# Query products ahead of key transposes in three batches, output rows ahead of the low part in the tail

### What is the reference?

```python
Q = phi(h @ Wq); K = phi(h @ Wk); V = h @ Wv          # phi = elu + 1, 16 heads of 64
S = cumsum(K V^T over time); z = cumsum(K over time)
out = (Q S) / maximum(Q z, 1e-6)
x = x + out @ Wo
```

### What was edited?

In batch 0 (all steps), in step 0 of batch 1 and in step 1 of the last batch the query product of the next pair stands ahead of the key transposes, and ScalarE's exponentials ahead of its copy in the same way (q_first). In batch 0 turn_out stands ahead of project_k. In batches 0 and 1 the transposes xn_T, ScalarE's copies of them and the low half move from step 6 to step 7. Several norm pieces and the high and low parts of Wo and Wf1 move between steps. In the tail VectorE does normalise_out between the two operations of the low part. normalise_out divides first and bounds the reciprocal by a minimum, in two operations of 128x256, instead of bounding the denominator and multiplying in one of 128x512. The declarations are left out below.

```diff
@@ -255,6 +255,10 @@
 
         def half(i):
             return slice(i * HEAD, (i + 1) * HEAD)
+
+        def q_first(turn, p):
+
+            return turn.attn == 0 or (p == 0 and turn.late is None) or (p == 1 and turn.front is None)
 
         def turned_to(p):
             return pr_k if p in (NP - 4, NP - 3) else ks
@@ -715,6 +719,8 @@
 
                 if p == 0 and turn.late is not None:
                     mlp_down(turn, range(NC - 1, NC))
+                elif p == 7 and turn.front is not None and turn.late is None:
+                    turn_rows(turn, "xn_T", "ln1", turn.front)
                 elif p == ffn1_slot(turn) and turn.front is not None:
                     sign_ffn(turn, "ffn1")
                 elif 2 <= p <= 4 and turn.back is not None:
@@ -735,7 +741,7 @@
 
                 if p == ffn1_slot(turn) - 1 and turn.front is not None:
                     turn_rows(turn, "ffn1_T", "ffn1", turn.front)
-                elif p == 6 and turn.front is not None:
+                elif p == 6 and turn.front is not None and turn.late is not None:
                     turn_rows(turn, "xn_T", "ln1", turn.front)
 
             def iteration(turn):
@@ -751,18 +757,20 @@
                     scores_first = p == 0 and turn.late is None
                     if sign_first:
                         slot_a(turn, p)
-                    if scores_first:
+                    if p + 1 < NP and q_first(turn, p):
                         project_q(b, p + 1)
                     if p + 1 < NP:
                         turn_k(b, p + 1)
                     if not sign_first:
                         slot_a(turn, p)
-                    if p + 1 < NP and not scores_first:
+                    if p + 1 < NP and not q_first(turn, p):
                         project_q(b, p + 1)
+                    if p >= 2 and b == 0:
+                        turn_out(b, p - 2)
                     if p + 2 < NP and not scores_first:
                         project_k(b, p + 2)
                     slot_of_passes(turn, p)
-                    if p >= 2:
+                    if p >= 2 and b > 0:
                         turn_out(b, p - 2)
                     slot_b(turn, p)
                     if p > 0:
@@ -1044,7 +1052,12 @@
                     exp_k(b, 1)
                 first_state(b, 0)
                 for p in range(NP):
-                    if p + 1 < NP:
+                    if p == 7 and not late:
+                        attention_input(turn)
+                    if p + 1 < NP and q_first(turn, p):
+                        exp_q(b, p + 1)
+                        copy_k_rows(b, p + 1)
+                    elif p + 1 < NP:
                         copy_k_rows(b, p + 1)
                         exp_q(b, p + 1)
                     if p == ffn1_slot(turn) - 1 and a is not None:
@@ -1055,18 +1068,18 @@
                         copy_out(b, p - 2)
                     if p == 5 and late:
                         copy_from_mx(turn, "ffn2_T", uT)
-                    if p == 6 and a is not None:
+                    if p == 6 and a is not None and late:
                         attention_input(turn)
                     if p == 4 and turn.back is not None:
                         copy_from_mx(turn, "wo", yT)
-                    if p == 3 and b == 0:
+                    if p == 1 and b == 0:
+                        act.wait_ge(back_w_loaded, 16 * 3)
                         act.activation(wo_hi[:], wo_raw[:], ACT.Copy).then_inc(wo_hi_set, 1)
                     if p == 5 and b == 0:
                         act.wait_ge(signT_set, 1)
                         act.activation(minus_half_signT[:], half_signT[:], ACT.Copy, scale=-1.0) \
                             .then_inc(minus_signT_set, 1)
-                    if p == 2 and b == 0:
-                        act.wait_ge(back_w_loaded, 16 * 3)
+                    if p == 3 and b == 0:
                         act.activation(wf1_hi[:], wf1_raw, ACT.Copy).then_inc(wf1_hi_set, 1)
                     if p + 1 < NP:
                         first_state(b, p + 1)
@@ -1188,14 +1201,13 @@
 
                 n = b * NP + (p + 1)
                 dve.wait_ge(av_filled, n)
-                dve.tensor_scalar(den[:], av_rows[:, :, :, HEAD], EPS_DEN, None, ALU.max).then_inc(den_max_set, 1)
-                dve.wait_ge(den_max_set, n)
-                dve.reciprocal(rden[:], den[:]).then_inc(rden_set, 1)
+                dve.reciprocal(rden[:], av_rows[:, :, :, HEAD]).then_inc(rden_set, 1)
                 dve.wait_ge(rden_set, n)
-                dve.tensor_tensor(o_rows[:].rearrange("p c (e j) -> p e c j", e=2), av_rows[:, :, :, 0:HEAD],
-                                  rden[:].unsqueeze(3).to_broadcast([P, 2, NC, HEAD]), ALU.mult) \
-                    .then_inc(out_rows_set, 1)
-
+                for e in range(2):
+                    last = dve.scalar_tensor_tensor(
+                        o_rows[:, :, e * HEAD:(e + 1) * HEAD], rden[:, e, :].unsqueeze(2).to_broadcast([P, NC, HEAD]),
+                        1.0 / EPS_DEN, av_rows[:, e, :, 0:HEAD], ALU.min, ALU.mult)
+                last.then_inc(out_rows_set, 1)
             def first_ffn_sum(turn):
                 a = turn.front
                 dve.wait_ge(mx_filled, turn.mx("ffn1"))
@@ -1290,25 +1302,25 @@
                     elif p == 5 and c is not None:
                         attention_residual(turn)
                         ln2_statistics(turn)
-                    elif p == 5 and b == 0:
-                        normalise("ln1", a + 2, x1_all[:, a % KEPT, :], rows["ln1"])
                     elif p == 7 and late is not None:
                         last_ffn(turn)
 
-                    if p + 1 < NP:
-                        phi(b, p + 1, "q")
                     mask_first = p == 0 and late is None
                     if mask_first:
                         mask(b, p)
+                    if p + 1 < NP:
+                        phi(b, p + 1, "q")
+                    if p == 1 and b == 0:
+                        normalise("ffn1", a + 2, x_rows, rows["ffn1"])
                     if p + 2 < NP:
                         phi(b, p + 2, "k")
                     if p >= NP - 2:
                         normalise_out(b, p - 1)
-                    if p == 4 and b == 0:
+                    if p == 2 and b == 0:
                         dve.wait_ge(wo_hi_set, 1)
                         dve.tensor_tensor(wo_lo[:], wo_raw[:], wo_hi[:].bitcast(F32), ALU.subtract) \
                             .then_inc(wo_lo_set, 1)
-                    elif p == 4 and b == 1:
+                    elif p == 2 and b == 1:
                         dve.wait_ge(wf1_hi_set, 1)
                         dve.tensor_tensor(wf1_lo[:], wf1_raw, wf1_hi[:].bitcast(F32), ALU.subtract) \
                             .then_inc(wf1_lo_set, 1)
@@ -1324,19 +1336,17 @@
                     if p == 0 and b == 0:
                         dve.wait_ge(x_loaded, a * 48)
                         statistics("ffn1", a + 2, x_rows)
-                    elif p == 1 and b == 0:
-                        normalise("ffn1", a + 2, x_rows, rows["ffn1"])
                     elif p == ffn1_slot(turn) and a is not None:
                         first_ffn_statistics(turn)
-                    elif p == 2 and b == 0:
+                    elif p == 1 and b == 0:
                         normalise("in", b + 2, x1_all[:, b % KEPT, :], y0_all[:, b % KEPT, :])
                     elif p == 2 and late is not None:
                         mlp_residual_statistics(turn)
-                    elif p == 3 and a is not None:
+                    elif p == (3 if b > 0 else 4) and a is not None:
                         normalise("ln1", a + 2, x1_all[:, a % KEPT, :], rows["ln1"])
                     elif p == 5 and c is not None:
                         normalise("ln2", c + 1, y1, rows["ln2"])
-                    elif p == 6 and a is not None:
+                    elif p == (7 if late is None else 6) and a is not None:
                         low_half(turn)
 
 
@@ -1387,8 +1397,11 @@
             for turn in turns:
                 iteration(turn)
 
-            mlp_low_half(tail)
+            dve.wait_ge(u_hi_set, B - 1)
+            dve.tensor_scalar(uT[:], mx[:], gb[:, 2:3], gb[:, 3:4], ALU.mult, ALU.add).then_inc(mx_drained, 1)
             normalise_out(B - 1, NP - 1)
+            dve.wait_ge(mx_drained, tail.mx("mlp_T"))
+            dve.tensor_tensor(u_lo[:], uT[:], u_hi[:].bitcast(F32), ALU.subtract).then_inc(u_lo_set, 1)
             for g in range(2):
                 dve.wait_ge(tail_oT_hi_set, g + 1)
                 dve.wait_ge(tail_oT_set, g + 1)
```

More of the change, by code:

```diff
@@ L157, in macaron_kernel @@
         tail_rows = {"ln2": kT[:, 1, :], "ffn2": kT[:, 0, :]}
-        den, rden = sb("den", [P, 2, NC]), sb("rden", [P, 2, NC])
+        rden = sb("rden", [P, 2, NC])
         o_rows = sb("o_rows", [P, NC, P])
@@ L237, in macaron_kernel @@
         half_filled = sem("half_filled")
```

(2 more changed lines are left out.)

### What did one profiled run look like?

How to read it: one execution, slowest core, us unless ns; L and a number is a source line. 1 busy time by engine, 2 the same in 40 slices (tenths; PEclk the granted TensorE clock), 3 DMA queues, 4 the chain that set the end, 5 groups by cost and what they waited for, 6 DMA issues and landing times.

```text
span 525.1 us, 19242 instructions
## 1 busy us (share of the span) xinstructions
PE 504.4 (96%) x8294; PEld 419.7 (80%) x8294; DVE 404.2 (77%) x1105; ACT 328.5 (63%) x655; POOL 156.7 (30%) x177
## 2 busy tenths in 40 slices
PE   5989899989999999999999999999999999999996
PEld 5668677878888878888888888888888887788876
DVE  5779788787688886897778976788768885678754
ACT  4657666667556676566746775567755667567452
POOL 5004330343133430433305322143403342033322
PEclk9989999999999999999999999999999999999999
DMA  7100000000000000000000000000100000000101
GB/s 221 26 3 22 4 2 23 2 2 3 2 22 2 2 22 11 14 4 23 1 21 3 3 22 1 22 2 4 22 1 2 3 17 6 3 2 2 24 1 40
DMA packets 11906, 8.10 MB, mean 15 GB/s; under 512 B 1456, under 2 KB 11312, under 8 KB 11824
## 3 DMA queue, kind: packets, MB, share of 16 engines
q1 hardware_dynamic: 10992, 6.49, 4.6%
q10 hardware_dynamic: 832, 0.39, 0.3%
HBM read 4.79 MB, written 2.10 MB: 13 GB/s over the span
## 4 chain that ended last, share of the span: by engine, by line
PE 63%; DVE 19%; ACT 11%; issue 4%; POOL 1%; DMA 0%; DVEq 0%; ACTq 0%
PE pr_k L514 6%; PE sc L663 6%; DVE probs L1182 6%; PE pr_q L514 5%; PE avs L681 5%; PE avs L700 4%; PE mx L497 4%; PE pr_k L627 3%; PE mx L466 3%; PE ks L644 3%; PE mx L468 2%; PE mx L467 2%; PE sc L514 2%; PE avs L514 2%; PE avs L689 2%
## 5 line engine op out<-in xcount | busy, mean ns | idle before, releaser
L371 POOL TENSOR_TENSOR oT_lo<-oT,oT_hi 128x512 fp32r<-128x512 f32 x63 | 81.5, 1294 | 155.7 <-ACT oT L1009 155.6
L1182 DVE TENSOR_TENSOR probs<-sc,causal 128x512 f32<-128x512 f32 x128 | 82.2, 684 | 7.9 <-PE sc L663 7.7
L1166 DVE SCALAR_TENSOR_TENSOR kT<-e_k,r_k 128x512 f32<-128x512 f32 x64 | 44.2, 690 | 27.1 <-ACT r_k L977 27.1
L1166 DVE SCALAR_TENSOR_TENSOR qT<-e_q,r_q 128x512 f32<-128x512 f32 x64 | 44.4, 693 | 20.3 <-ACT r_q L984 19.2
L983 ACT ACTIVATE e_q<-pr_q 128x512 f32<-128x512 f32 x64 | 38.3, 599 | 34.2 <-PE pr_q L514 34.2
L663 PE MATMUL sc<-qT,kT 64*64 64x128 f32 (+1 forms) x2048 | 55.5, 247 | 0.0
L995 ACT ACTIVATE k_rows<-pr_k 128x384 f32<-128x384 f32 x64 | 31.5, 492 | 31.0 <-PE pr_k L627 31.0
L663 PEld LDWEIGHTS sc<-qT,kT 64*64 64x64 f32 x2048 | 49.5, 135 | 1.5 <-issue 1.5
L976 ACT ACTIVATE e_k<-pr_k 128x512 f32<-128x512 f32 x64 | 38.5, 601 | 18.0 <-PE pr_k L514 18.0
L1195 DVE TENSOR_TENSOR o_rows<-avs,rden 128x512 f32<-128x512 f32 x64 | 44.3, 692 | 2.2
L700 PE MATMUL avs<-v_aug,probs 128*64 128x65 f32 x1024 | 43.9, 228 | 0.0
(11 more groups left out here) (240 smaller groups left out, 1249.0 us busy)
## 6 DMA issues: line engine op xcount, KB each, us to landing
x_in<-in_L_attn_x SPq DMA_DIRECT2D x15, 64.0 KB, 2.6
x_in<-in_L_attn_x SPq DMA_DIRECT2D x7, 128.0 KB, 2.1
out<-x SPq DMA_DIRECT2D x7, 128.0 KB, 1.8
out<-x SPq DMA_DIRECT2D x14, 64.0 KB, 2.1
w_raw<-in_L_attn_Wv SPq DMA_DIRECT2D x1, 512.0 KB, 4.0
w_raw<-in_L_attn_Wk SPq DMA_DIRECT2D x1, 512.0 KB, 4.7
w_raw<-in_L_attn_Wq SPq DMA_DIRECT2D x1, 512.0 KB, 5.5
wo_raw<-in_L_attn_Wo SPq DMA_DIRECT2D x1, 512.0 KB, 6.9
```

The source lines that it names most:

```text
L371: pool.tensor_tensor(oT_lo[:, p, :], oT[:, p % 2, :], oT_hi[:, p, :].bitcast(F32), ALU.subtract) \
L1166: dve.scalar_tensor_tensor(to[:, p % 3, :], e[:], 1.0, r[:], ALU.min, ALU.add).then_inc(phi_set, 1)
L1182: dve.tensor_tensor(probs[:, p % 2, e, :, :].rearrange("p (n m) t -> p n m t", n=2), sc[e][:].rearrange("p (n m t) -> p n m t", n=2, t=P), ...
```

### How fast was the old version?

| what | value |
|---|---|
| time, median of 3 runs | 526.81 us (526.07 to 526.94) |
| profiled execution, own time | 526.9 us |
| span of the profile | 525.1 us |
| TensorE (PE) busy | 504.4 us, 96% of the span |
| VectorE (DVE) busy | 404.2 us, 77% |
| ScalarE (ACT) busy | 328.5 us, 63% |
| granted TensorE clock, mean | 0.996 of full speed |
| TensorE busy in 20 to 30, 30 to 40, 60 to 70 us | 8.14, 9.07, 9.03 of 10 us |
| TensorE busy in 200 to 300, 300 to 400 us | 99.47, 99.48 of 100 us |
| granted clock in 20 to 30, 30 to 40 us | 0.95, 0.88 |

### What was expected?

TensorE was taken to set the time: 526.8 us, less 2.1 of removed waits, plus 3.2 of new waiting in batch 0 and 0.5 in the last batch, gave 528.4 us, range 525.2 to 530.6.

### Faster or slower?

New time over old: 1.0204, so slower.

The changed kernel takes 537.08 us, median of 4 runs (536.93 to 537.59), against 526.44 us for the kernel before in the same call: ratio 1.0204, 95% interval 1.0188 to 1.0220, so 10.6 us slower. The forecast was 528.4 us with a range up to 530.6; the direction holds, the size does not. The profiled execution took 537.15 us itself, its span is 535.4 us.

The account below looks back on a forecast made before the run.

Parts of the forecast that it names:

- The transposes xn_T fill the wait at the end of batches 0 and 1: Ends of batches 0 and 1: four transposes fill the 0.97 us wait and its like, about 0.5 us gained each.
- The copy of the keys behind the exponential pair, and the output transposes waiting for the states: Batch 0: project_k waits for the later key copy, output transposes for VectorE's states; 0.8 us new waiting in five steps.
- less 0.8 us as wo_lo moves: Batch 0: wo_lo moves from one step to another, taking some 0.8 us off the new waiting, leaving 3.2 us.
- In the last batch the query product fills the wait for kT, and the copy then costs 0.5 us net: Last batch: the 0.86 us wait is filled, but project_k stands behind pair and copy; about 0.5 us lost net.
- The tail saves 0.40 us: Tail: output rows no longer stand behind the low part, so the 0.40 us wait goes.
- The minimum saves 0.1 us per pair: Division by minimum: about 0.1 us less latency per head pair, counting only where TensorE waits for it.
- What the change removes: Waits for kT, at the ends of batches 0 and 1 and in the tail: together some 2.1 us gained.
- 0.7 us of the wait for kT filled by the query product: Batch 0: the 1.86 us wait for kT filled in part by three query passes of about 0.23 us each.

### Why was the prediction wrong?

The prediction said slower, and it was; it gave 528.4 us, and the kernel took 537.08. The main cause of the measured loss is the place of one VectorE operation. The change moves the transposes xn_T of the next batch, and with them the low half xn_lo, from step 6 to step 7 in batches 0 and 1. In step 7 xn_lo stands behind the division and the masks, and the division waits for TensorE's last products. So TensorE waits 3.05 and 2.94 us for xn_lo at the ends of the two batches, and then runs its next products in part at the lower clock; with the waits filled by idle transposes, the clock stayed up and the kernel took 2.6 us less. With xn_lo moved ahead of the division, its inputs being there by then, the changed kernel took 528.66 us: 8.4 us of the loss are this alone. With the move to step 7 as the only change the kernel before took 533.84 us instead of 526.69. The second cause is the new order of query products, key transposes, key copies and output transposes: with it put back the changed kernel took 530.57 us, 6.5 us less.

- **The transposes xn_T fill the wait at the end of batches 0 and 1, about 0.5 us gained each time.** This step failed. The wait itself shrank as said, from 0.97 to 0.25 us. But only TensorE's list was followed there. The transposes are the head of a chain, transposes, two ScalarE copies, xn_lo, first key product, and its tail went through VectorE's list behind work that is not ready until TensorE is. 1.0 us of gain was forecast and 4.4 and 3.9 us were added at the two ends, of which about 0.5 us each are the transposes themselves, which left step 6. The filling itself works where the low half does not stand behind: with both causes of loss taken away batch 1 took 0.8 us less than before, a middle batch 0.2 us less, so about 0.6 us are gained there, an estimate, as other pieces moved in batch 1 too.
- **The copy of the keys behind the exponential pair, and the output transposes waiting for the states, cost 0.8 us in each of five steps of batch 0, less 0.8 us as wo_lo moves.** The mechanism was right and the size too small. Beside the changed kernel with the orders put back, these five steps of batch 0 (2 to 6) are 1.9, 1.2, 1.3, 1.3 and 0.6 us longer, 6.2 us together where 4.0 were forecast; the gain by wo_lo came as said, 1.0 us. From the project_k of step 4 to that of step 5 it took 6.23 us, against 4.97 in the kernel before. With only the copy put ahead of the pair such a step took 5.74 us: 0.77 us remain with TensorE's order, and ScalarE's order adds 0.49 us. So one 0.8 us stood for two costs that add up. The first of the five has a wait of 1.92 us for the states and the slow clock behind it (0.60 from 36 to 40 us), and this wait was not in the sum at all. On VectorE the norm of the next batch, moved ahead of the masks, waits there 1.25 us for GpSimd; but with the orders put back and the norm left where it is TensorE waits only 0.39 us, and 1.55 us with ScalarE's order alone put back, so it takes TensorE's new order to make the wait. In step 0 of batches 0 and 1 TensorE had the query product first already, and only ScalarE's order is new.
- **In the last batch the query product fills the wait for kT, and the copy then costs 0.5 us net.** This held: 0.86 us of waiting became 1.05 us, and the step ended 0.5 us later against the kernel before.
- **The tail saves 0.40 us.** This held: the transposes of the output rows follow TensorE's products with no wait. The last stretch, from step 2 of the last batch to the end, is 0.8 us shorter, 0.2 us of it up to step 7.
- **The minimum saves 0.1 us per pair, and only where TensorE waits.** Reciprocal to last output row took 0.99 us in a middle batch (314.18 to 315.17), where denominator bound to last output row took 1.13 us (303.04 to 304.17). Each middle batch became 0.22 us shorter (62.04 to 61.82 us from one to the next), and the shortening lies between steps 6 and 7. The list of waits has none there, but the output transposes of step 6 start 0.52 us after the last query product before (299.37 to 299.89 us) and 0.27 us after it in the changed kernel (310.74 to 311.01). The division is the only part of the change that acts in these batches, and with the move to step 7 as the only change they stayed as long as before (62.05 us), so the division is the cause. The 1.1 us over batches 2 to 6 were left out of the sum, which took TensorE to have nothing to gain there.
- **What the change removes was put at 2.1 us, with 0.7 us of the wait for kT filled by the query product.** With the low half early and the orders of before, the kernel took 521.66 us, 5.1 us less than the kernel before. Of that 2.2 us were forecast: 1.0 for xn_T, 0.4 for the tail and 0.8 for wo_lo. Missed were the middle batches and the start: up to step 2 batch 0 is 1.7 us ahead, where the wait of 1.86 us for kT became 1.40 us and the clock, 0.57 behind it from 29 to 33 us in the profile before, stayed at 1.00; 0.5 us of that are lost again in the next step. Which of the moved pieces shortened this wait was not separated.

The changed kernel with only the low half moved forward took 528.66 us, close to the 528.4 us that were forecast. That is a coincidence of two errors: the new orders, forecast to cost 3.8 us (4.0 in batch 0 and 0.5 in the last batch, less 0.7 for the filled wait), cost 6.5, and the rest of the change, forecast to gain 2.2 us, gained 5.1.

The Trainium skill, "Perfetto Trace Analysis", section Optimization Strategy, says to find the gaps of the bound engine, to see which instruction updates the semaphore it waits on, and to make those dependencies start sooner. The runs bear it out: moving xn_lo by 3.1 us (71.93 to 68.79 us) closed a gap of 3.05 us that the list of waits gives no releaser for.

### What carries over to other kernels?

When a piece of work is moved to fill a wait, follow it to its last consumer through the list of every engine on the way: here the wait that it filled was 1 us, and the one that its last link made was 3 us, for all that stood ahead of that link. Put an operation whose inputs are ready ahead of one that waits for the bound engine; on an engine that works in order, the idle time in front of a wait (1.47 us of VectorE here) is lost for everything behind it. When two products swap places on one engine, check which of their readers on the next engine frees the buffer that is wanted first: putting one copy of ScalarE back ahead of two exponentials was worth 2.8 us.

### What did the runs show of the hardware?

A wait can cost more than its length, but not every wait does. In the profiled executions the granted clock fell behind waits of 1.86 us (kernel before, mean 0.57 from 29 to 33 us), 1.92 us (changed kernel, 0.60 from 36 to 40 us) and 3.05 us (changed kernel, 0.67 from 72.8 to 77.9 us), and stayed at 1.00 behind one of 1.55 us (changed kernel with only ScalarE's order put back) and one of 1.40 us (low half early and all orders put back). The lower level, a clock of 0.50, is 1.2 GHz; products of 512 columns then start 0.43 us apart instead of 0.23. Whether the clock falls can differ between executions of one kernel: the kernel before, with its wait of 1.86 us, took 526.94 us at a mean clock of 0.994 in one and 526.02 us at 1.000 in another, and with the move to step 7 as the only change it took 535.0 us at 0.988 or 532.4 us at 0.997. With 24 idle transposes in each of the changed kernel's two waits of 3 us the clock stayed at 1.00 (72.0 to 77.5 us) and the kernel took 2.6 us less. The Trainium skill, "TensorE: Matmul & The Clock Gate", section What's actually happening, names two states of the array's clock, 1.2 and 2.4 GHz, set by how busy the engine has been; the two spacings here, one nearly twice the other, agree with it.

The multiplication by the reciprocals took VectorE 0.69 us as one operation of 128x512 and 0.75 us as two of 128x256 that also take the minimum (0.42 us each, overlapped). So the two cost 0.06 us, less than the 0.20 us from the bound to the reciprocal (303.04 to 303.24 us in the kernel before) that went away.
